# A ring of 24 for results, the second block list in pieces between blocks, and 24 blocks woven into the last twelve attention steps

**Profile.** The page is one execution under the profiler, slowest core; times in us unless marked ns, Lnnn a source line. Parts: engine busy times, 40 slices in busy tenths (PEclk is TensorE's granted clock), DMA queues, the critical chain, the costliest instruction groups (busy, mean ns, idle before and its releaser), DMA issues.

```text
span 662.2 us, 22964 instructions
## 1 busy us (share of the span) xinstructions
PE 556.2 (84%) x6379; PEld 457.3 (69%) x6379; DVE 495.9 (75%) x1939; ACT 443.3 (67%) x1217; POOL 449.1 (68%) x646
## 2 busy tenths in 40 slices
PE   0789999999899999999959849879999999999200
PEld 0456777777577777776746538879999999999200
DVE  7368999999889999999998835566566666666332
ACT  1467888888778888888838836546677777777200
POOL 4533347888867888888847776776666666665465
PEclk9989999999989999999979967879999999999755
DMA  3131212322213223222104611334335456464399
GB/s 98 46 90 53 64 44 68 89 70 84 77 50 86 71 70 84 70 81 63 41 23 125 211 36 58 83 112 134 84 116 151 116 164 235 115 194 122 136 328 320
DMA packets 76221, 70.51 MB, mean 106 GB/s; under 512 B 15539, under 2 KB 65110, under 8 KB 76135
## 3 DMA queue, kind: packets, MB, share of 16 engines
q1 hardware_dynamic: 67431, 52.46, 28.0%
q0 software_dynamic: 8448, 16.93, 7.5%
q10 hardware_dynamic: 256, 0.07, 0.1%
HBM read 92.80 MB, written 25.91 MB: 179 GB/s over the span
## 4 chain that ended last, share of the span: by engine, by line
PE 56%; DVE 11%; issue 10%; DMA 6%; SPq 6%; POOL 5%; ACT 2%; ACTq 1%; DVEq 1%; another core or an unknown queue 0%; POOLq 0%
PE ps L758 15%; PE ps L741 8%; PE ps L605 6%; PE ps L679 6%; PE ps L619 6%; PE ps L663 4%; DMA k_bd<-results_by_slot 3%; SPq L455 3%; PE ps L652 2%; DVE peak L1205 2%; PE ps L730 2%; DMA results_by_slot<-yw,home_i 2%; PE ps L699 1%; PE ps L702 1%; POOL rows_by_expert L911 1%
## 5 line engine op out<-in xcount | busy, mean ns | idle before, releaser
L983 POOL DMA_INDIRECT results_by_slot<-yw,home_i x136 | 133.2, 979 | 67.1 <-DVE home_i L1307 47.5
L911 POOL DMA_INDIRECT rows_by_expert<-routed,place_i x128 | 126.7, 990 | 35.9 <-issue 32.5
L758 PE MATMUL ps<-rows_t,wall 128*128 128x128 f32 x1088 | 148.2, 281 | 0.0
L758 PEld LDWEIGHTS ps<-rows_t,wall 128*128 128x128 f32 x1088 | 136.8, 197 | 0.1
L1317 DVE SCALAR_TENSOR_TENSOR act_t<-ps,wall,silu 128x128 f32<-128x128 f32 x272 | 82.8, 346 | 69.2 <-ACT silu L852 56.6
L852 ACT ACTIVATE silu<-ps,wall 128x128 f32<-128x128 f32 x272 | 85.0, 363 | 57.5 <-PE ps L758 55.7
L790 ACT COPY probs_t<-ps 128x512 f32<-128x512 f32 x128 | 69.1, 589 | 37.9 <-PE ps L619 37.5
L741 PE MATMUL ps<-wall,act_t 128*128 128x128 f32 x544 | 86.6, 283 | 8.8 <-DVE act_t L1317 6.2
L619 PEld LDWEIGHTS ps<-ident,probs 128*128 128x128 f32 x512 | 55.7, 143 | 54.8 <-issue 32.8
L679 PE MATMUL ps<-turned,kq_by_dim 128*128 128x256 f32 x256 | 75.0, 417 | 9.1 <-DVE rope_mul L1184 6.8
L1205 DVE TENSOR_REDUCE peak<-ps 128x16 f32<-128x1024 f32 x64 | 77.6, 1213 | 5.1 <-PE ps L605 5.1
(11 more groups left out here) (180 smaller groups left out, 1070.2 us busy)
## 6 DMA issues: line engine op xcount, KB each, us to landing
wall<-weights_by_expert SPq DMA_DIRECT2D x136, 450.0 KB
rows<-rows_by_expert SPq DMA_DIRECT2D x136, 65.0 KB
k_bd<-results_by_slot SPq DMA_DIRECT2D x16, 512.0 KB, 5.0
x_sb<-in_x SPq DMA_DIRECT2D x64, 64.0 KB, 2.2
ctx_in<-in_ctx SPq DMA_DIRECT2D x64, 64.0 KB, 2.6
k_bd<-k_rot SPq DMA_DIRECT2D x256, 16.0 KB
out<-x_sb SPq DMA_DIRECT2D x16, 256.0 KB, 4.4
results_by_slot<-yw,home_i POOLq DMA_INDIRECT x136
```

Of the source, the lines that this page charges most:

```text
L758: last = nc.tensor.matmul(ps[:, 2 * r + w, c * P:(c + 1) * P], wall[:, q, w * H + c * P:w * H + (c + 1) * P], rows_t[:, r, :], start=True, ...
L911: nc.gpsimd.indirect_dma_start(out=rows_dram, out_offset=bass.IndirectOffsetOnAxis(ap=place_i[:, row, slot:slot + 1], axis=0), in_=routed[ ...
L983: nc.gpsimd.indirect_dma_start(out=result_dram, out_offset=bass.IndirectOffsetOnAxis(ap=home_i[:, r, :], axis=0), in_=yw[:, r, :], in_offs ...
```

**Starting point.**

| | before |
|---|---|
| time, median of three | 667.26 us |
| profiled execution, time and span | 664.7 us, 662.2 us |
| PE / PEld busy | 556.2 us (84%) / 457.3 us |
| DVE / ACT / POOL busy | 495.9 / 443.3 / 449.1 us |
| results_by_slot scatters (L983 POOL) | 136, mean 979 ns, 133.2 us |
| rows_by_expert scatters (L911 POOL) | 128, mean 990 ns, 126.7 us |
| first / last home_i copy (L1307 DVE) | 395.5 / 614.4 us |
| granted clock, mean | 0.932 |

**Computes.**

```python
x = x + tanh(g_xattn[0]) * attention(layernorm(x), ctx_1024)   # 128 sequences of 64 rows, 16 heads of 8
x = x + tanh(g_ffn[0]) * experts(layernorm(x))                 # E, TOP_K, D, H = 8, 2, 128, 256

def experts(xt):
    logits = xt @ gate_w.T + gate_b
    top_v, top_i = jax.lax.top_k(logits, TOP_K)
    h0 = jnp.einsum('td,ehd->eth', xt, w0) + b0[:, None, :]
    h1 = jnp.einsum('td,ehd->eth', xt, w1) + b1[:, None, :]
    out_all = jnp.einsum('eth,edh->etd', h0 * silu(h1), w2) + b2[:, None, :]
    sel = the two experts of top_i for each row
    return (softmax(top_v) * sel).sum(axis=1)
```

**Modification.** Result buffers, home indices and weights get 24 slots with a semaphore each. The second list is split at its waits, and two pieces follow each block's steps on VectorE. The first 24 blocks are woven, two to a step, into the last twelve attention steps (k = 22 to 33). Of the later laps, two are unrolled and twelve run in a loop of three laps (24 blocks), passed four times. The semaphores for rows continue those of x. The row and weight buffers keep eight slots.

```diff
-WOVEN = 2
+WOVEN = 3
+RING = 24
+LOOPED = 5
...
-        if k >= LAP + SCATTER - 8:
-            for n in range(2 * (k - LAP - SCATTER + 8), 2 * (k - LAP - SCATTER + 9)):
-                block_step(n // 8, n % 8)
+        if k >= LAP + SCATTER - 4 * WOVEN:
+            first = 2 * (k - LAP - SCATTER + 4 * WOVEN)
+            for n in range(first, first + 2):
+                block_step(n // 8, n % 8, 0)
...
-def block_steps(engine, lap):
-    with engine.Fori(WOVEN, BLOCKS // 8) as ii:
-        lap(ii, 8)
-    lap(BLOCKS // 8, BLOCK_DRAIN)
+def block_steps(engine, block_step):
+    for lap in range(WOVEN, LOOPED):
+        for k in range(8):
+            block_step(lap, k, 0)
+    with engine.Fori(0, (BLOCKS // 8 - LOOPED) // 3) as turn:
+        for lap in range(LOOPED, LOOPED + 3):
+            for k in range(8):
+                block_step(lap, k, turn)
+    for k in range(BLOCK_DRAIN):
+        block_step(BLOCKS // 8, k, 0)
...
+def ring_slot(lap, k, lag):
+    return (8 * lap + k - lag) % RING
+def ring_turns(lap, k, lag, turn):
+    return turn + (8 * lap + k - lag) // RING
...
-        yw = sb("yw", [P, 8, D])
-        home_i = sb("home_i", [P, 8, 1], I32)
-        weight = sb("weight", [P, 8, 1])
+        yw = sb("yw", [P, RING, D])
+        home_i = sb("home_i", [P, RING, 1], I32)
+        weight = sb("weight", [P, RING, 1])
...
-        y_out = [sem(f"y_scattered{i}") for i in range(8)]
+        y_out = [sem(f"y_scattered{i}") for i in range(RING)]
...
             def block_step(ii, k, turn):
                 if block_runs(ii, k, META):
...
-                    if block_runs(ii, k, META + 8):
-                        dve.wait_ge(y_out[q], 16 * (ii + (k - META) // 8))
-                    nc.vector.tensor_copy(home_i[:, q, :], rows[:, q, D + 1:D + 2]).then_inc(home_done, 1)
+                    if block_runs(ii, k, META + RING):
+                        dve.wait_ge(y_out[r], 16 * ring_turns(ii, k, META, turn))
+                    nc.vector.tensor_copy(home_i[:, r, :], rows[:, q, D + 1:D + 2]).then_inc(home_done, 1)
...
             dve.wait_ge(base_s, T // 4)
             nc.vector.tensor_copy(pad_i[:], base[:]).then_inc(pad_ready, 1)
-            n = count_blocks(lst_early, marks, blocks_of)
-            nc.vector.tensor_tensor(left[:], blocks_of[:], taken[:], ALU.subtract).then_inc(lst, 1)
-            dve.wait_ge(lst, n + 1)
-            list_words(n + 1, left, taken, (BLOCKS - EARLY) // 8, 1)
-            block_steps(dve, lap)
+            def rest_of_list():
+                yield from count_blocks(lst_early, marks, blocks_of)
+                nc.vector.tensor_tensor(left[:], blocks_of[:], taken[:], ALU.subtract).then_inc(lst, 1)
+                yield
+                dve.wait_ge(lst, lst_early + 4)
+                yield from list_words(lst_early + 4, left, taken, (BLOCKS - EARLY) // 8, 1)
+            rest = rest_of_list()
+            def block_and_list(ii, k, turn):
+                block_step(ii, k, turn)
+                next(rest, None)
+                next(rest, None)
+            block_steps(dve, block_and_list)
```

More of the change, by code:

```diff
@@ L92, in steps, with block, laps, woven @@
         step(T // LAP - 1, k)
-        if k >= LAP + SCATTER - 8:
-            for n in range(2 * (k - LAP - SCATTER + 8), 2 * (k - LAP - SCATTER + 9)):
-                block_step(n // 8, n % 8)
-def block_steps(engine, lap):
-    with engine.Fori(WOVEN, BLOCKS // 8) as ii:
-        lap(ii, 8)
-    lap(BLOCKS // 8, BLOCK_DRAIN)
[L105 to L112, removed]
+        if k >= LAP + SCATTER - 4 * WOVEN:
[12 more added lines that the diff above has]
+        block_step(BLOCKS // 8, k, 0)
+assert (BLOCKS // 8 - LOOPED) % 3 == 0 and RING == 24 and 8 * LOOPED - BLOCK_DRAIN >= RING
+def block(lap, k, lag, turn):
+    return 24 * turn + (8 * lap + k - lag)
+def laps(lap, k, lag, turn):
+    return 3 * turn + (lap + (k - lag) // 8)
+def ring_slot(lap, k, lag):
+    return (8 * lap + k - lag) % RING
+def ring_turns(lap, k, lag, turn):
+    return turn + (8 * lap + k - lag) // RING
+def woven(lap):
+    return lap < WOVEN
 def rows_bank(ii, k):
@@ L120, in result_bank, with block_runs @@
     return 5 if woven(ii) else 6 + r
-def block_runs(ii, k, lag):
-    return not isinstance(ii, int) or 0 <= 8 * ii + k - lag < BLOCKS
+def block_runs(lap, k, lag):
+    return 0 <= 8 * lap + k - lag < BLOCKS
 def flamingo_block(nc, a, out):
@@ L306, in flamingo_block @@
         setup_done = sem("setup_done")
-        x_in = [sem(f"x_in{i}") for i in range(8)]
+        x_in = [sem(f"x_in{i}_then_rows") for i in range(8)]
         c_in = [sem(f"ctx_in{i}") for i in range(4)]
@@ L365, in flamingo_block @@
         words_in = sem("block_words_in")
-        r_in = [sem(f"rows_in{i}") for i in range(8)]
+        r_in = x_in
         rt_done = sem("rows_turned")
@@ L549, in _ @@
                 load_blocks(lap, True)
-            for q in y_out:
-                sp.wait_ge(q, 16 * BLOCKS // 8)
+            for q in range(RING):
+                sp.wait_ge(y_out[q], 16 * ((BLOCKS - 1 - q) // RING + 1))
             rd = result_dram.rearrange("(p t s) d -> p t s d", s=2, p=P)
@@ L718, in step, with block_step @@
                     last.then_inc(misc_done, 1)
-            def block_step(ii, k):
+            def block_step(ii, k, turn):
                 if block_runs(ii, k, ROWS_T):
-                    j = block(ii, k, ROWS_T)
-                    pe.wait_ge(r_in[k], 16 * ii + 16)
+                    j = block(ii, k, ROWS_T, turn)
+                    pe.wait_ge(r_in[k], 16 * laps(ii, k, ROWS_T, turn) + (16 * T // 8 + 16))
                     if block_runs(ii, k, ROWS_T + 1):
@@ L731, in block_step @@
                 if block_runs(ii, k, RESULT):
-                    j = block(ii, k, RESULT)
+                    j = block(ii, k, RESULT, turn)
                     r = (k - RESULT) % 2
@@ L745, in block_step @@
                 if block_runs(ii, k, HIDDEN):
-                    j = block(ii, k, HIDDEN)
+                    j = block(ii, k, HIDDEN, turn)
                     r = (k - HIDDEN) % 2
@@ L749, in block_step @@
                     pe.wait_ge(rt_ready, j + 1)
-                    pe.wait_ge(wall_in[q], 16 * (ii + (k - HIDDEN) // 8) + 16)
+                    pe.wait_ge(wall_in[q], 16 * laps(ii, k, HIDDEN, turn) + 16)
                     if block_runs(ii, k, HIDDEN + 2):
                         pe.wait_ge(act_done, j - 1)
-                    elif block_runs(ii, k, HIDDEN) and j == 0:
+                    elif j == 0:
                         pe.wait_ge(pt_ready, 2 * T)
@@ L761, in block_step @@
                         last.then_inc(done, 1)
-            def lap(ii, count):
-                for k in range(count):
-                    block_step(ii, k)
             steps(pe, step, block_step)
-            block_steps(pe, lap)
+            block_steps(pe, block_step)
         @program.scalar
@@ L855, in block_step @@
                 if block_runs(ii, k, RESULT):
-                    j = block(ii, k, RESULT)
+                    j = block(ii, k, RESULT, turn)
                     act.wait_ge(yb_done, j + 1)
[L858 to L863, removed]
+                    nc.scalar.activation(yw[:, ring_slot(ii, k, RESULT), :], y[:, (k - RESULT) % 2, :], ACT.Copy,
+                                         scale=weight[:, ring_slot(ii, k, RESULT), :]).then_inc(yw_done, 1)
             steps(act, step, block_step)
-            block_steps(act, lap)
+            block_steps(act, block_step)
         @program.gpsimd
@@ L972, in step, with block_step @@
                     norms(ii, k)
-            def block_step(ii, k):
+            def block_step(ii, k, turn):
                 if block_runs(ii, k, RESULT):
-                    j = block(ii, k, RESULT)
-                    r = (k - RESULT) % 8
+                    j = block(ii, k, RESULT, turn)
+                    r = ring_slot(ii, k, RESULT)
                     due = counted(pool, j + 1)
@@ L986, in block_step @@
                         oob_is_err=False).then_inc(y_out[r], 16)
-            def lap(ii, count):
-                for k in range(count):
-                    block_step(ii, k)
             steps(pool, step, block_step)
-            block_steps(pool, lap)
+            block_steps(pool, block_step)
             def finish(lap, k):
@@ L1071, in count_blocks @@
                                         edges[:].unsqueeze(1).to_broadcast([P, E, T]), ALU.is_gt).then_inc(lst, 1)
+                yield
                 dve.wait_ge(lst, n + 2)
                 nc.vector.tensor_reduce(counts[:], over[:], AX.X, ALU.add).then_inc(lst, 1)
+                yield
                 dve.wait_ge(lst, n + 3)
-                return n + 3
             def list_words(n, counts, first, laps, part):
@@ L1167, in list_words @@
                     n += 1
-                return n
+                    assert n == lst_early
             cells_made = 9
@@ L1296, in step, with block_step @@
```

(21 more changed lines are left out.)

**Forecast.** TensorE bounds undisturbed blocks. Savings of 27 us, against costs of 2, 1 to 2 and 3 us, with GpSimd's floor allowing 25 us at most, gave a forecast of 20 us less: 647 us, range 639 to 657.

**Effect.** Faster: a run takes 2.4% less time than it did.

The changed kernel takes 650.08 us (median of 4 runs, 648.71 to 651.35) against 666.06 us for the kernel before on the same chip (median of 4 runs). The ratio is 0.9758, 95% interval 0.9719 to 0.9796: 2.4% faster, 16 us. The profiled execution took 651.35 us with a span of 649.6 us (before 664.7 us and 662.2 us), so this pair of traces shows 12.6 us of the gain: the profiled run is the slowest of the four of the changed kernel.

The account below looks back on a forecast made before the run.

Parts of the forecast that it names:

- Where blocks run undisturbed TensorE is the limit, at 1.43 us a block: Undisturbed blocks: TensorE busy for all of a 20 us window, 182 matmuls, 13 to a block, 1.43 us each.
- Eight blocks earlier are worth 11.5 us, and 4 us more by the clock: Attention steps leaving TensorE idle: eight blocks moved there save 8 x 1.43 = 11.5 us, keeping the clock some 4 us more.
- The ring takes away about 5 us of waits: Waits for landed scatters: the larger ring removes them, 2.98 us in one row and about 5 us in all.
- a lag of about 16 blocks, inside 24: GpSimd's result scatters: its lag should peak near 16 blocks, inside the 24 slots.
- The list in pieces is worth 7 us and costs 2 us on VectorE: Second list into VectorE's gaps: saves a 5.17 us stop plus clock loss, about 7 us; nearly filling VectorE costs 2 us.
- One more change of function tables, 1 to 2 us: ScalarE: one more change of its function tables costs 1 to 2 us.
- three passes back through the long loop, 3 us: Loop body of 24 blocks: three passes back may cost code fetches, 3 us.
- GpSimd's floor near 597 us: GpSimd's scatters and small work from 381.15 us end near 597 us at the earliest, limiting the gain to 25 us.
- the last 40 us stay as they are: End of the kernel: its last 40 us were to remain unchanged.
- The way in which it would have been slower: Woven steps: GpSimd delays norms, TensorE leaves near 450 us instead of 423 us; 670 us. Chance of slower 0.04.

Follow-up runs that it names:

- ring alone: The changed kernel with the weave and the list undone together, keeping the ring of 24 and its loop of three laps: 662.39 us against 665.34 us, ratio 0.9957.

**Why the prediction held in its total, and where its terms were off.**

**The main cause.** The kernel is 16 us faster because 24 result slots let TensorE run ahead of GpSimd, the slow engine around the end of attention; with them the eight blocks moved forward bring 6.8 us and the list in pieces 6.4 us, and without them the two bring 2.8 us together. In the last attention steps GpSimd issues two scatters a tile for the rows sorted by expert and one a block for the results, each about 0.98 us of its time and 1.28 us from start to start. With 24 blocks woven in, it issues its 17th result scatter at 437.56 us, when TensorE has just opened its 31st block. With eight slots VectorE has to wait for such a scatter before it can go on with its part of the blocks, and TensorE waits for VectorE: with only the slots' reach set back to eight, the changed kernel took 661.66 us instead of 650.08 us (ratios to the kernel before 0.9958 and 0.9758, a difference of 13.3 us, uncertain by 2.8 us), and VectorE's waits for landed scatters rose from none to 20.4 us. The weave alone, in the kernel before, gained nothing (ratio 1.0000, 0.9981 to 1.0018); with 24 slots and the list in one stretch the same weave brings the ratio from 0.9957 to 0.9854.

The Trainium skill, page "DMA: Bandwidth & Descriptors", section "Anatomy of one DMA — SWDGE (gpsimd) path", says that a DMA from GpSimd pays about 2 us that do not depend on its size, most of it until the write is confirmed. By that the trace agrees: a result scatter of the changed kernel lands 2.3 us (median) after its issue, so a slot is held well beyond the 0.98 us that GpSimd spends on it.

**Where blocks run undisturbed TensorE is the limit, at 1.43 us a block.** Right: from 500 to 520 us TensorE is busy 20.00 of 20 us in both kernels, and all but 0.5 us of the lead is won before that. Starts are 1.45 us apart.

**Eight blocks earlier are worth 11.5 us, and 4 us more by the clock.** Too large, and this is the step that missed most. The first block does start 15.0 us earlier, but the lead is 11.2 us at block 8 and 7.8 us at block 15, and with the weave alone undone the kernel is 6.8 us slower (ratio 0.9861 against 0.9758, uncertain by 2.8 us), not 15.5 us. The prediction priced a woven block at its steady 1.43 us. In the changed kernel the first eight blocks take 21.3 us, 2.7 us each (before, in later steps: 17.5 us), as TensorE works in program order and meets attention's own chain between the blocks. From 380 us until block 8 opens at 401.22 us it waits 4.9 us for the turned tile of ScalarE, whose changes of function tables stand in the same stretch. Timeline of the changed kernel:

```profile
381.33 1.28 ACT L875 ACT_TABLE_LOAD   x1
...
383.78 0.44 PE L726 MATMUL ps<-ident,mixed 128*128 128x128 f32 x2 [1.49 <-ACT turned L817]
...
389.35 1.28 ACT L857 ACT_TABLE_LOAD   x1
...
391.02 1.28 ACT L875 ACT_TABLE_LOAD   x1
...
394.80 0.39 PE L732 MATMUL ps<-by_row,turned 128*128 128x8 f32 x2 [1.65 <-ACT turned L817]
```

No run took this chain apart. The better clock did come: the grant from 390 to 400 us is 0.83, with the weave undone 0.50 as before the change. What it brings by itself was not isolated; it is inside the 6.8 us.

**The ring takes away about 5 us of waits.** Mis-sized both ways, since its worth depends on what leans on it. Alone it brings 2.9 us; under weave and pieces it brings 13.3 us. The prediction did count GpSimd's work (a lag of about 16 blocks, inside 24), but booked the ring at the waits that were visible before. It should have been booked as the condition of the weave. The count itself was about right: when GpSimd starts on its 25th result, at 452.91 us, TensorE is opening its 41st block, 16 further on, of which three are the distance between opening a block and its result.

**The list in pieces is worth 7 us and costs 2 us on VectorE.** 6.4 us net (with the list in one stretch again: ratio 0.9854 against 0.9758, uncertain by 2.8 us). Its gain was priced right: with the list in one stretch TensorE stops for 6.16 us. No cost is seen: the pieces run from 429.77 to 445.46 us, and from 430 to 440 us VectorE is busy 9.27 us and TensorE all 10.00 us.

**One more change of function tables, 1 to 2 us; three passes back through the long loop, 3 us.** The tables are there: one more pair, a load of 1.28 us for the exponential and 1.28 us for SiLU, at 389.35 and 391.02 us; how much of it lies on the path was not isolated. The loop costs nothing measurable: with weave, list and the ring's reach all undone and only the changed form of the code kept, the ratio is 0.9988 (0.9967 to 1.0009).

**GpSimd's floor near 597 us.** Never reached (its terms as named add up to 595.6 us, not 597). Its last result scatter is issued at 606.71 us. Its lag was gone by about 530 us, and from there it waited for blocks again, as before the change. The end was TensorE's, whose last matmul starts at 601.64 us. That the last 40 us stay as they are held within 1.4 us: from the end of the last result scatter to the end of the span it is 41.9 us, before 40.5 us.

**The way in which it would have been slower.** The prediction feared that GpSimd would hold back attention's norms, so that TensorE follows it out of the woven steps. TensorE following GpSimd does happen where the slots reach only eight blocks back, but through the slots: there block 24 starts at 436.57 us instead of 428.57 us and block 32 at 458.39 us instead of 441.02 us. It is what the ring prevents, and even then the time only came back to 661.66 us, or 664.13 us with the weave alone, not 670 us.

**What the sum left out.** At block 48 of the changed kernel TensorE waits 3.24 us for rows and then runs two blocks at half clock. Between the openings of blocks 47 and 51 lie 12.15 us, where steady blocks take 5.80 us: 6.35 us. The kernel before had like losses around blocks 32 and 40, 3.5 us together, so the change gives back about 3 us here. The 20 us forecast and the 16 us measured differ by about as much, but the terms differ by more. As the parts add up on a ring of 24, the weave brought 6.8 us for 15.5 us forecast, the ring 2.9 us for 5 us and the list 6.3 us for 7 us, 11.5 us less in all; of the 6 to 7 us of costs none but the table loads is seen. The two errors cancel in part, so that the total came within about 3 us of the measured time is partly luck.

**What to carry to other kernels.**

A longer ring is worth little by the waits it removes today and much by the work that it allows to be moved: before moving work in front of a slow engine, count how many items it will be behind at the peak (16 here) and give the ring more slots than that, with some left over for scatters that have not landed; with eight slots here the move brought 0.0 us, with 24 it brought 6.8 us. How few slots would have done was not run. Work woven into the idle gaps of an in-order engine runs at the pace of the chain around it (2.7 us a block here), not at its own (1.45 us), so price it by the idle time that remains in those steps; that is drawn from one case. A serial stretch of small instructions on an engine with a third of its time free can be cut at its waits and dealt out between blocks at no visible cost.

**What the runs showed that was not expected.**

**The loads stall behind the sent list.** In every trace a block opens late that is the first whose rows are loaded behind the second list's write to DRAM: block 40 where 16 blocks are woven (before: 2.55 us after the one ahead of it, weave undone: 3.59 us, ring alone: 3.05 us, code's form alone: 3.91 us), block 48 where 24 are (changed: 4.86 us; slots' reach undone: 2.67 us; list in one stretch: 3.68 us; weave alone: 3.53 us), where 1.45 us is normal. In the changed kernel the rows of that block are issued here, in the timeline of SyncE's queue:

```profile
458.96 0.33 SPq L543 DMA_DIRECT2D rows<-rows_by_expert  x1
...
459.94 0.33 SPq L512 DMA_DIRECT2D block_words<-blk_word  x1
...
461.07 0.76 SPq L543 DMA_DIRECT2D rows<-rows_by_expert  x1
```

The load at 458.96 us is for block 47, which TensorE opens at 462.82 us; the one behind the list's write, at 461.07 us, is for block 48, which opens at 467.68 us, 6.6 us later. The records of single DMA packets show what is slow: a packet of rows, 520 bytes, takes 28 ns (median), but 6 to 10 of them take 1.5 to 3.3 us in each of the eight traces, all starting 2.2 to 5.3 us after this write is issued, and none so long stands anywhere else. A fetch of code is not the common cause: in the kernel before no packet of the instruction queues starts between 452.1 and 477.1 us, and its slow packets start from 468.96 to 471.23 us. That the write of 48 single words is what delays the rows is argued from this order; no run moved it.

**The clock comes back late after a wait.** Timeline of the changed kernel on TensorE behind that wait:

```profile
467.94 1.13 PE L768 MATMUL ps<-wall,act_t 128*128 128x128 f32 x4
468.86 1.91 PE L785 MATMUL ps<-rows_t,wall 128*128 128x128 f32 x8
...
471.63 1.92 PE L785 MATMUL ps<-rows_t,wall 128*128 128x128 f32 x8
...
474.08 1.06 PE L785 MATMUL ps<-rows_t,wall 128*128 128x128 f32 x8
```

Eight matmuls take 1.91 and 1.92 us in the two blocks behind the wait of 3.24 us and 1.06 us in the third: 1.2 GHz, then 2.4 GHz again. So a wait of 3.24 us cost 6.35 us. The Trainium skill, page "TensorE: Matmul & The Clock Gate", section "Part 1: The HAM clock gate", says that the slow state is the default and that activity releases it; by that rule these rows agree, as does the grant of 0.50 from 390 to 400 us before the change, where the engine was busy 4.74 of 10 us.
